# Second layer's attention: the values' product taken for two query tiles in every second step, between scores and turning

## The edit

In steps with an odd n-3 the values are multiplied for tiles n-4 and n-3 in one matmul of 256 moving columns, directly behind the scores; the job follows, and behind it both heads of tile n-2 are turned. In the other steps no values are multiplied: the first head is turned behind the scores, and the second behind the job. Only TensorE's instructions change; those of the other engines keep their order.

```diff
--- before.py
+++ after.py
@@ -1121,7 +1121,8 @@
                             job = ("Y", 0, 0)
                         elif before and n == 3:
                             job = ("Y", 1, 1)
-                        step = (n, own, late(n - T_LAG), job, late(n - V_LAG))
+                        both = late(n - V_LAG) if (n - V_LAG) % 2 else None
+                        step = (n, own, late(n - T_LAG), job, both)
                         if own or any(x is not None for x in step[2:]):
                             out.append(step)
                     return out
@@ -1412,10 +1413,10 @@
                                                        start=part == 0, stop=part == 1)
                                 mm.then_inc(s_full[j].sem, 1)
 
-                        def turned(n, back):
+                        def turned(n, back, heads):
 
                             it = hp - back
-                            for j in range(2):
+                            for j in heads:
                                 pe.wait_ge(p_full.sem, p_full.at(it, 2 * n + j))
                                 for half in range(2):
                                     free, e = (((t_dve, 2 * n - 1), (t_dve, 2 * n - 2)),
@@ -1429,20 +1430,21 @@
 
                         def values(n, back):
 
-                            it, bv, c0 = hp - back, (hp - back) % 2, (n % 4) * P
+
+                            it, bv, c0 = hp - back, (hp - back) % 2, (n % 4 - 1) * P
                             pe.wait_ge(t_act.sem, t_act.at(it, 2 * n + 1))
                             pe.wait_ge(t_dve.sem, t_dve.at(it, 2 * n + 1))
-                            if n == 0:
+                            if n == 1:
                                 pe.wait_ge(v_ready.sem, v_ready.at(it, 1))
-                            if n % 4 == 0:
+                            if n % 4 == 1:
                                 pe.wait_ge(o_taken.sem, o_taken.at(it, n // 4 - 1))
                             for t in range(TPB):
                                 for j in range(2):
 
-                                    mm = pe.matmul(o_bank[j * L1_D:(j + 1) * L1_D, c0:c0 + P],
+                                    mm = pe.matmul(o_bank[j * L1_D:(j + 1) * L1_D, c0:c0 + 2 * P],
                                                    v[:, bv, t, j * L1_D:(j + 1) * L1_D],
-                                                   probsT[:, n % 2, j, t * P:(t + 1) * P],
-                                                   start=n % 4 == 0 and t == 0,
+                                                   probsT[:, :, j, t * P:(t + 1) * P],
+                                                   start=n % 4 == 1 and t == 0,
                                                    stop=n % 4 == 3 and t == TPB - 1, skip_group_check=True)
                             if n % 4 == 3:
                                 mm.then_inc(o_full.sem, 1)
@@ -1450,8 +1452,10 @@
                         for n, own, t, job, v_ in plan:
                             if own:
                                 scores(n)
-                            if t:
-                                turned(*t)
+                            if v_:
+                                values(*v_)
+                            elif t:
+                                turned(*t, (0,))
                             if job and own:
                                 pe.wait_ge(s_free[0].sem, s_free[0].at(now, n))
                             if job and job[0] == "P":
@@ -1467,8 +1471,8 @@
                                     mm = pe.matmul(slots[0][:, i * C:(i + 1) * C], oT[:, i * P:(i + 1) * P],
                                                    wo[:, it * C:(it + 1) * C], start=True, stop=True)
                                 mm.then_inc(y_full.sem, 1)
-                            if v_:
-                                values(*v_)
+                            if t:
+                                turned(*t, (0, 1) if v_ else (1,))
 
                     turns(pe, body)
                     for g in range(NG):
```

## The program it belongs to

```python
def _L1_attn_ref(x, qkv_w, out_w, bias_p, bias_a, rope_freqs):
    ...
    q = _rope(q, c, s)
    k = _rope(k, c, s)
    scores = jnp.einsum('bhqd,bhkd->bhqk', q, k) * SCALE
    p = jnp.maximum(bias_p, 0.01)
    a = jnp.maximum(bias_a, 0.01)
    dist = jnp.abs(pos[None, :] - pos[:, None])
    kb = -p * jnp.log1p(a * dist)
    attn = jax.nn.softmax(scores + kb[None], axis=-1)
    out = jnp.einsum('bhqk,bhkd->bhqd', attn, v)
    out = out.transpose(0, 2, 1, 3).reshape(Bb, Ss, H * D)
    return out @ out_w.T
```

## Baseline

| what | value |
|---|---|
| time, median of 2 runs | 1315.97 us (1311.58 to 1320.36) |
| time of the profiled execution | 1304.6 us |
| its span on the slowest core (core 0) | 1302.8 us |
| TensorE busy over the span | 1099.7 us (84%) |
| VectorE, ScalarE, GpSimd busy | 840.0, 691.2, 615.2 us |
| the values' matmuls (line 1442) | 2048 records, first start 228.8 us, last start 641.3 us |
| their busy time | 125.8 us |
| the transposes (line 1426) | 1024 records, 125.6 us |
| the scores (line 1409) | 512 records, 137.0 us |

### One profiled run, no edit

The page is one execution under the profiler, slowest core; times in us unless marked ns, Lnnn a source line. Parts: engine busy times, 40 slices in busy tenths (PEclk is TensorE's granted clock), DMA queues, the critical chain, the costliest instruction groups (busy, mean ns, idle before and its releaser), DMA issues. The chain is left out here.

```text
span 1302.8 us, 24621 instructions; the slowest of 8 cores (1284.6 to 1302.8 us)
## 1 busy us (share of the span) xinstructions
PE 1099.7 (84%) x9498; PEld 755.4 (58%) x9514; DVE 840.0 (64%) x1714; ACT 691.2 (53%) x1333; POOL 615.2 (47%) x682
## 2 busy tenths in 40 slices
PE   6562867989999999999989689866899989977787
PEld 4452644878788788888757446643233326432257
DVE  7979255777977778777586358643777744665533
ACT  5432346776877868776466337523366553024453
POOL 5998114666766767665366035212355540612210
PEclk8676778999999999999999889978699999987797
DMA  7500013543325234340041001101501500010100
GB/s 222 149 2 1 1 42 88 132 121 89 82 66 118 58 88 91 68 97 2 10 135 32 12 17 34 26 9 41 157 28 38 182 9 6 0 56 32 35 1 5
DMA packets 47023, 77.52 MB, mean 59 GB/s; under 512 B 14210, under 2 KB 20866, under 8 KB 45883
## 3 DMA queue, kind: packets, MB, share of 16 engines
q1 hardware_dynamic: 46908, 75.95, 22.9%
HBM read 34.53 MB, written 2.69 MB: 29 GB/s over the span
## 5 line engine op out<-in xcount | busy, mean ns | idle before, releaser
L1377 POOL TENSOR_TENSOR l_probs<-l_probs,l_row_inv 128x1024 f32<-128x1024 f32 x128 | 242.4, 1914 | 135.6 <-DVE l_row_inv L1492 135.6
L1504 DVE CUSTOM_DVE_ANT_0 l_probs<-bank,l_neg_bias 128x1024 f32<-128x1024 f32 x128 | 151.7, 1222 | 50.3 <-PE bank L1409 50.3
L1566 ACT ACTIVATE l_probs<-l_probs,l_neg_max 128x1024 f32<-128x1024 f32 x128 | 146.4, 1147 | 7.1 <-DVE l_neg_max L1504 5.2
L1409 PE MATMUL bank<-l_k_rows,l_q_rows 128*128 128x512 f32 x512 | 137.0, 410 | 8.9 <-DVEq L1156 6.3
L1426 PE MATMUL bank<-ident,l_probs 128*128 128x128 f32 x1024 | 125.6, 275 | 4.8 <-ACT l_probsT L1576 4.8
L1576 ACT COPY l_probsT<-bank 128x512 f32<-128x512 f32 x128 | 74.4, 584 | 101.9 <-PE bank L1426 101.8
L2729 ACT ACTIVATE l_probs_T<-bank 128x512 f32<-128x512 f32 (+1 forms) x192 | 86.7, 490 | 78.3 <-PE bank L2593 77.0
L1442 PE MATMUL bank<-l_probsT,l_v 128*64 128x128 f32 x2048 | 125.8, 276 | 0.0
L1442 PEld LDWEIGHTS bank<-l_probsT,l_v 128*64 128x64 f32 x2048 | 110.6, 137 | 24.7 <-ACT l_probsT L1576 16.8
L1426 PEld LDWEIGHTS bank<-ident,l_probs 128*128 128x128 f32 x1024 | 114.8, 141 | 17.2 <-ACT l_probsT L1576 6.1
L2664 DVE TENSOR_REDUCE l_lowest<-bank 128x1 f32<-128x128 f32 (+7 forms) x128 | 92.4, 750 | 38.9 <-PE bank L2575 38.8
(11 more groups left out here) (436 smaller groups left out, 2339.7 us busy)
## 6 DMA issues: line engine op xcount, KB each, us to landing
residual<-x_new SPq DMA_DIRECT2D x128, 64.0 KB, 2.0
l_k_rows<-l_roped_high SPq DMA_DIRECT2D x56, 128.0 KB
l_k_rows<-l_roped_low SPq DMA_DIRECT2D x56, 128.0 KB
f_coef<-in_L_up_weights SPq DMA_DIRECT2D x3, 1536.0 KB, 16.5
f_coef<-in_L_down_weights SPq DMA_DIRECT2D x9, 512.0 KB
f_w<-in_L_w SPq DMA_DIRECT2D x2, 2304.0 KB, 14.7
f1l_v_skewed<-f1l_v SPq DMA_DIRECT2D x32, 130.0 KB, 2.3
l_q_rows<-l_roped_low SPq DMA_DIRECT2D x30, 128.0 KB
```

Source lines behind the costliest of these rows:

```text
L1377: nc.gpsimd.tensor_tensor(p, p, rinv[:, u:u + 1].broadcast_to([P, L]), ALU.mult).then_inc(p_full.sem, 1)
L1409: mm = pe.matmul(slots[j][:, i * 512:(i + 1) * 512], q_rows[:, odd, j, n * P:(n + 1) * P], k_rows[:, part, odd, j, i * 512:(i + 1) * 512], ...
L1504: nc.vector.tensor_tensor_reduce(probs[:, ring_of(now, n), j, :], slots[j][:, :], nbias[:, odd, j, c0:c0 + L], 1.0, HUGE, ALU.add, ALU.min ...
L1566: nc.scalar.activation(p, p, ACT.Exp, bias=nmax[:, u:u + 1], scale=-1.0, accum_out=rsum[:, u:u + 1]).then_inc(e_full.sem, 1)
```

## On the chip

Slower: a run takes 9.3% more time than it did.

The changed kernel takes 1434.22 us (median of 11 runs) against 1313.17 us of the kernel before (10 runs). The ratio is 1.0932, with a 95% interval of 1.0867 to 1.0998: 122 us, 9.3%, slower.

What follows compares the result with a forecast made beforehand. It took TensorE, busy 59.29 of 60 us, as the bottleneck of the second layer's attention. Waits of +92 us less 9 us for shorter values gave +83 us, hence 1400 us, 8 times in 10 between 1360 and 1435 us.

Steps and rivals of the forecast that it cites:

- +92 us of waits: Second layer's attention: sum of the new waits put on TensorE by the other engines' unchanged order, +92 us.
- The slot of a value projection freed late by ScalarE: Steps 5 and 6: ScalarE frees the slot late, 1.7 us lost twice in 7 pairs, 24 us.
- The sum of the output projection: VectorE's sum comes 3.4 us after its job, with 0.97 covered: 2.4 us twice in 8 pairs, 38 us.
- VectorE's copies and what follows from them: Steps 0, 2, 4: copies wait for the reciprocal, the next job waits again, 25 us; another 5 us in step 1.
- 9 us less work on TensorE: Values' matmuls: half the weight loads, columns streamed unchanged, save 9 us over 64 tiles, 17 us at best.
- 0.14 us less for each tile: Values' matmuls: estimated saving per tile from half the weight loads, against 1.97 us for one tile's 32 records.
- The strongest way to the other side: The engines' slack absorbs the waits, only the shorter values remain: 1303 us; within 2% was given 0.09.

## Afterwards

### Why the prediction was right in its direction and too low

The main cause of the 122 us is that TensorE now turns the second head (in even steps both heads) behind the job and has nothing left behind the turning. ScalarE and VectorE, which go through their steps in the old order, come to the work that TensorE waits for only behind the copies of these heads: waits of 102.2 us in the stage, 9.8 us before. With TensorE's instructions untouched, but the exponentials (in odd steps the first one), the freeing of slots and the sum of the output projection moved ahead of the copies of the second head on ScalarE and VectorE, the kernel took 1330.85 us, 1.0185 times the kernel before instead of 1.0932. With the values ahead and the turning last, but one tile in every step as before, it took 1458.25 us, 1.1045 times the kernel before, and the same waits stood in its trace (26.3 us for the value projections' slot, 31.1 us for the sum of the output projection, 19.0 us for VectorE's copies). The waits bring with them the second part of the loss, TensorE's slower clock: 29 us more busy time for the same instructions.

Point by point, the prediction (+92 us of waits, -9 us for the shorter values, 1400 us, at most 1435 us):

- *The slot of a value projection freed late by ScalarE, 24 us:* held, 26.4 us in 14 waits of at most 1.9 us.
- *The sum of the output projection, 38 us:* held in its mechanism; 29.7 us, 14 waits of about 2.1 us where 16 of 2.4 us were counted.
- *VectorE's copies and what follows from them, 25 + 5 us:* held as a whole. Turning and the values waited 19.7 us for the copies, and 10.2 us more came from VectorE's late reductions and projection products.
- *Not in the sum:* the output projection itself waits 14.3 us for ScalarE's copy of its input, or for its slot. The changed kernel's waits are thus 92.4 us more than before (102.2 - 9.8). That this is the predicted sum of the waits is in part luck: one term was 8 us too large, and one of 14.3 us was missing.
- *9 us less work on TensorE:* here the prediction failed. It put the clock's loss at nothing, with TensorE's work all at the full clock, though its own waits left TensorE idle. The estimate of 0.14 us less for each tile came without a working, but its size held for the values alone: at the full clock 32 records of 256 columns take 3.67 us, where twice 32 of 128 columns took 2 x 1.97 us, 0.27 us less for two tiles. Yet TensorE was busy 27 us more in the stage (436.2 against 409.0 us), because the granted clock fell from 1.00 to a mean of 0.94: in the kernel with the other engines' order changed, the same TensorE instructions kept it busy for 402 us at a clock of 1.00, against 431 us, both on core 0. The values, 125.8 us before, took 122.7 us; the scores, unchanged, took 12 us more. Seven throw-away matmuls ahead of the scores in four of a pair's eight steps, in time that TensorE waited anyway, brought the scores back from 141.6 to 129.4 us, the mean clock to 0.97 and the stage 16 us down on the mean of the cores. This turn from -9 to +27 us is the 36 us by which 1400 us was too low. 29 of them are the clock; the other 7 are that TensorE's whole busy time at the full clock fell by some 2 us and not by 9, why is not shown. The measured 1434.22 us lies at the edge of the range, and the ratio times the time before, 1435.6 us, just beyond it.
- *The strongest way to the other side, that the slack of the engines absorbs the waits (1303 us):* did not occur. (1303 us would be 13 us below the 1315.97 us that the kernel before had taken; its own 9 us give 1307 us.) The slack was there, with ScalarE idle for 1.31 us while an exponential's input lay ready, but it could not be used in the old order.

### What to carry to other kernels

Moving instructions on one engine changes what every other engine finds ready when: for each wait of the moved engine, go through what the releasing engine has in its program ahead of the release, and count what work the waiting engine still has meanwhile. If a move puts a producer last in a step, move the consumers' other work ahead of its copies in the same change; that alone took the kernel here from 1.0932 to 1.0185 times the time before, some 100 us. Where a sum adds waits to TensorE, give it a second term for the clock: here 95 us of new idle time came with 29 us of slower work.

### What the runs showed of the hardware

In the second layer's attention of the changed kernel the granted clock fell although no wait of TensorE for another engine was longer than 2.4 us. The timeline around one fall:

```profile
436.96 2.09 PE L1410 MATMUL bank<-l_k_rows,l_q_rows 128*128 128x512 f32 x8
...
440.04 1.07 PE L1427 MATMUL bank<-ident,l_probs 128*128 128x128 f32 x8 [0.98 <-DVE l_probsT L1522]
...
443.08 1.46 PE L1471 MATMUL bank<-l_wo,l_oT 128*128 128x128 f32 x8 [1.97 <-issue]
...
444.33 1.91 PE L1427 MATMUL bank<-ident,l_probs 128*128 128x128 f32 x8
...
447.99 3.78 PE L1410 MATMUL bank<-l_k_rows,l_q_rows 128*128 128x512 f32 x8 [1.74 <-DVE x_tok L1531]
```

and the granted clock (third figure from the end) of two stretches in it:

```profile
443.00:446.20 3.20, 3.12 (x16) 2.80 (x16) 0.68 (x2) 1.23 (x3) 1.21 (x1) 0.61 0.57 129
448.00:451.70 3.70, 3.70 (x8) 2.48 (x8) 1.40 (x3) 3.15 (x7) 3.17 (x2) 0.50 0.02 4
```

After waits of 0.98 and 1.97 us the same eight transposes take 1.91 us that had taken 1.07 us, and after 1.74 us more the eight scores take 3.78 instead of 2.09 us: the granted clock is 0.50 there, the lower of its two levels, 1.2 instead of 2.4 GHz. The Trainium skill, "TensorE: Matmul & The Clock Gate", section "Part 1: The HAM clock gate (the "warmup" mystery)", describes the lower level as the default, which activity releases; these rows agree, as do the throw-away matmuls, with which the mean rose from 0.94 to 0.97.

How far the clock falls is not the same on all cores. With the values' matmuls narrowed to 128 columns, TensorE was idle for 102 us of the stage on cores 2 and 5 alike, but the mean granted clock was 0.96 on core 2 and 0.93 on core 5, and the stage took 525.3 and 537.4 us. Why the cores differ is not shown.
